# Other starting addresses in SBUF for the matmul operands of a fused hypergraph-convolution kernel

## The chip, the cores and the metric

The kernel runs on one NeuronCore of a Trainium2 chip. The metric is the device time of one execution in microseconds (us); lower is better. A time given in ns is marked. TensorE (PE in the profile) multiplies matrices: one operand is loaded into the array (the stationary operand, a row of "PEld"), the other is streamed past it (the moving operand, a row of "PE"). VectorE (DVE), ScalarE (ACT) and GpSimd (POOL) do the element-wise work, SyncE (SP) issues the DMAs.

## What is computed

`x` is 32 samples of 256 x 256, `adj` 32 matrices of 256 x 256, all fp32. `hypergraph_conv` is applied twice with a ReLU and a layer norm between, and the sum with the input is normalised once more:

```python
def hypergraph_conv(x, adj, W, b):
    H = (adj != 0).astype(x.dtype)
    w = adj.reshape(N, -1)[:, :C]
    xw = jnp.einsum('ncd,hd->nch', x, W)
    Dn = jnp.einsum('nce,ne->nc', H, w)
    Dn = jnp.where(Dn > 0, 1.0 / Dn, 0.0)
    Be = H.sum(axis=1)
    Be = jnp.where(Be > 0, 1.0 / Be, 0.0)
    m = Be[:, :, None] * jnp.einsum('nce,nch->neh', H, xw)
    out = Dn[:, :, None] * jnp.einsum('nce,neh->nch', H, m)
    return out + b

h = jax.nn.relu(hypergraph_conv(x, adj, W1, b1))
h = layer_norm(h, gamma, beta)
y = hypergraph_conv(h, adj, W2, b2)
out = _layernorm(x + (y + x))
```

W1 is 512 x 256 and W2 is 256 x 512.

## The kernel before

It is written by hand: every engine has a program of its own, and semaphores with constant or loop-dependent targets order them. Sample i is worked on in a **slot**; in one slot TensorE does, in this order (the lines are those of the profile):

1. `hidden` (L403, L408): z = p W1, 24 matmuls of 256 columns. Stationary `p_hi`/`p_lo`, moving `w1_hi`/`w1_lo`.
2. `aggregate_y` (L446, L451) for the sample before: 12 matmuls of 256 columns. Stationary `a_hi`/`a_lo`, moving `y_hi`/`y_lo`.
3. `build_a` (L370, L372) for the next sample: A = H B^-1 H^T, 8 matmuls of 258 and 256 columns. Stationary `ht`, moving `hb_hi`/`hb_lo`.
4. `transpose_r` (L417): 8 fp32 transposes of 128 columns. Stationary `r`, moving `ident`.
5. `aggregate_x` (L385, L390) for the next sample: 12 matmuls of 256 columns. Stationary `x_hi`/`x_lo`, moving `a_hi`/`a_lo`.
6. `project` (L429, L434): y = r W2, 24 matmuls of 256 columns. Stationary `r_hi`/`r_lo`, moving `w2_hi`/`w2_lo`.

Every fp32 product is made of three, with a high part in the reduced type fp32r and a low part that is the rest (`_hi`, `_lo`); the other engines make these parts (for example L953 and L691 those of r, L1056 and L1071 those of the scaled H). There is one weight load for each matmul, also where two in a row have the same stationary operand. The order of TensorE's instructions is fixed by the program's text. A loop runs over most of the slots in pairs; slots 0 to 3 and the last ones are written out.

Where a tensor lies in SBUF is set by the order of the `sb(...)` calls alone: one after another along each partition, each rounded up to 32 bytes. The tensors named `fill...` are never read or written; they move what follows them by their own size. All operands of the matmuls are whole multiples of 512 bytes long, and each slice of them that a matmul reads starts at a multiple of 512 bytes from the tensor's start. So one number is enough for a tensor: its start modulo 512. Worked out from the shapes (the first tensor of the program lies at 128 modulo 512), before:

| operand | start modulo 512 | operand | start modulo 512 |
|---|---|---|---|
| `w1_hi`, `w1_lo` | 0 | `a_hi`, `a_lo` (both buffers) | 96 |
| `w2_hi`, `w2_lo` | 0 | `ht` | 96 |
| `hb_hi`, `hb_lo` | 32 | `ident`, `ident_b` | 128 |
| `y_hi`, `y_lo` | 32 | `x_hi`, `x_lo` | 160 |
| `p_hi`, `p_lo`, `r_hi`, `r_lo` | 64 | `r` and all that is declared after it | 160 |

Of the kernel before, what the change touches and what calls it, by code (L numbers as in the profile page):

```python
# [34 lines left out]
F32R = mybir.dt.float32r  # L35
# [3 lines left out]
P = 128  # L39
# [4 lines left out]
def hypergraph_resnorm_kernel(nc, x, adj, W1, b1, gamma, beta, W2, b2, out):  # L44
    N, C, DI = x.shape
    DH = W1.shape[0]
    DO = W2.shape[0]
    CT, ET, DT, HT_, OT = C // P, C // P, DI // P, DH // P, DO // P
# [6 lines left out]
    with ExitStack() as ctx:  # L55
        def sb(name, shape, dt=F32):
            return ctx.enter_context(nc.sbuf_tensor(name, shape, dt))
# [5 lines left out]
            return ctx.enter_context(nc.semaphore(name))  # L63


        ident = sb("ident", [P, P])
        ident_b = sb("ident_b", [P, P], BF16)
        eps = sb("eps", [P, 1])
        fill0 = sb("fill0", [P, 24])


        w1_hi = sb("w1_hi", [P, DT, DH], F32R)
        w1_lo = sb("w1_lo", [P, DT, DH], F32R)
        w2_hi = sb("w2_hi", [P, HT_, DO], F32R)
        w2_lo = sb("w2_lo", [P, HT_, DO], F32R)
        fill32 = sb("fill32", [P, 8])
        hb_hi = sb("hb_hi", [P, ET, 2 * C], F32R)
        hb_lo = sb("hb_lo", [P, ET, C], F32R)
        y_hi = sb("y_hi", [P, CT, DO], F32R)
        y_lo = sb("y_lo", [P, CT, DO], F32R)  # L80
        fill64 = sb("fill64", [P, 8])
        p_hi = sb("p_hi", [P, DT, C], F32R)
        p_lo = sb("p_lo", [P, DT, C], F32R)
        r_hi = sb("r_hi", [P, HT_, C], F32R)
        r_lo = sb("r_lo", [P, HT_, C], F32R)
        fill96 = sb("fill96", [P, 8])
        a_hi = [sb(f"a_hi{j}", [P, CT, C], F32R) for j in range(2)]
        a_lo = [sb(f"a_lo{j}", [P, CT, C], F32R) for j in range(2)]
        ht = sb("ht", [P, ET, C], F32R)
        fill160 = sb("fill160", [P, 16])  # L90
        x_hi = sb("x_hi", [P, CT, DI], F32R)
        x_lo = sb("x_lo", [P, CT, DI], F32R)
        r = sb("r", [P, CT, DH])
# [1060 lines left out]
```

## Time and profile before

| | us |
|---|---|
| median of 3 runs (348.23 to 348.9) | 348.26 |
| the profiled execution | 349.21 |
| its span, first to last instruction | 347.3 |
| of it TensorE busy with matmuls | 333.0 |
| of it VectorE busy | 322.3 |
| one slot in the steady part | 10.09 |

The profile gives an instruction's start and its duration. A matmul's duration (0.28 us for 256 columns) holds the way through the array, and the next one starts long before it is over. What a matmul takes of TensorE's time is therefore the distance from its start to the start of the next, and that is read from the timeline: two rows, the difference of their starts, divided by the number of matmuls between them. The timeline's starts are rounded to 0.01 us, so a distance over 24 matmuls is good to about 0.5 ns for one matmul, and one over two to 5 ns.

### The profile page before, as it was taken

To read this page: it belongs to the slowest core of one execution; us is meant where nothing else is said; L and a number is where in the kernel's file an instruction comes from. 1 tells how busy PE (TensorE), PEld (TensorE's weight loads), DVE (VectorE), ACT (ScalarE), POOL (GpSimd) and SP (SyncE) were. 2 spreads that over 40 slices of the span, in tenths; PEclk is the share of its full clock that TensorE was granted. 3 is DMA by queue.
4 is the path that set the end of the run, shared out by engine and by line. 5 is a ranking of instruction groups with operands and counts; after the bars stand their busy time and mean duration, and the time that the engine had idled before them with its cause. 6 is when DMAs were issued, how large, how long until landed. Compare 5 with 4: busy or idle time off the path is not lost.

```text
span 347.3 us, 10535 instructions
## 1 busy us (share of the span) xinstructions
PE 333.0 (96%) x2866; PEld 330.3 (95%) x2866; DVE 322.3 (93%) x1083; ACT 250.2 (72%) x595; POOL 208.8 (60%) x260
## 2 busy tenths in 40 slices
PE   7699999999999999999999999999999999999972
PEld 6599999999999999999999999999999999999971
DVE  3788999999999999999999999999999999999984
ACT  5587567877777777777777877777787777778543
POOL 2257776555677655567775555677555667755420
PEclk9999999999999999999999999999999999999997
DMA  7612242232333222233322323332223333210002
GB/s 232 206 52 78 76 109 72 80 96 76 106 106 106 73 91 78 77 104 106 106 73 93 76 79 102 106 106 88 78 76 81 100 106 106 76 60 18 29 33 91
DMA packets 31582, 31.27 MB, mean 90 GB/s; under 512 B 17968, under 2 KB 18640, under 8 KB 31568
## 3 DMA queue, kind: packets, MB, share of 16 engines
q1 hardware_dynamic: 31568, 31.11, 30.9%
q8 instruction: 6, 0.10, 0.1%
q14 instruction: 8, 0.07, 0.1%
HBM read 18.78 MB, written 8.39 MB: 78 GB/s over the span
## 4 chain that ended last, share of the span: by engine, by line
PE 88%; DMA 3%; DVE 3%; SPq 1%; issue 1%; ACT 1%; POOL 1%; ACTq 0%; DVEq 0%; POOLq 0%
PE ys L429 16%; PE zr L403 16%; PE qs L446 8%; PE ps L385 8%; PE ys L434 8%; PE zr L408 8%; PE zr L417 8%; PE qs L451 4%; PE aps L370 4%; PE aps L372 4%; PE ps L390 4%; DMA beta_all<-in_L_gnn_beta_dram 3%; DVE r_lo L691 1%; POOL hb_hi L1056 1%; SPq L297 0%
## 5 line engine op out<-in xcount | busy, mean ns | idle before, releaser
L1056 POOL TENSOR_TENSOR hb_hi<-ht,edge_inv 128x512 fp32r<-128x512 f32 x31 | 32.3, 1041 | 104.0 <-DVE edge_inv L761 104.0
L948 ACT ACTIVATE r<-v 128x512 f32<-128x512 f32 x64 | 40.5, 632 | 41.1 <-DVE v L609 41.1
L403 PE MATMUL zr<-w_hi,p_hi 128*128 128x256 f32 x256 | 64.5, 277 | 1.6 <-DVE w_lo L548 1.6
L403 PE MATMUL zr<-w_lo,p_hi 128*128 128x256 f32 x256 | 64.4, 276 | 0.0
L429 PE MATMUL ys<-w_hi,r_hi 128*128 128x256 f32 x256 | 61.5, 277 | 0.5 <-ACT r_hi L953 0.5
L429 PE MATMUL ys<-w_lo,r_hi 128*128 128x256 f32 x256 | 61.3, 276 | 0.0
L1049 POOL TENSOR_TENSOR y_lo<-y,y_hi 128x256 fp32r<-128x256 f32 x64 | 47.7, 763 | 11.6 <-ACT y_hi L942 11.6
L609 DVE SCALAR_TENSOR_TENSOR v<-zr,node_inv,b_all 128x512 f32<-128x512 f32 x64 | 47.7, 745 | 3.8 <-PE zr L408 2.0
L408 PE MATMUL zr<-w_hi,p_lo 128*128 128x256 f32 x256 | 50.2, 278 | 0.0
L1079 POOL TENSOR_TENSOR x_lo<-x_in,x_hi 128x512 fp32r<-128x512 f32 x32 | 46.8, 1461 | 5.1 <-DVE hb_lo L572 5.1
L403 PEld LDWEIGHTS zr<-w_hi,p_hi 128*128 128x128 f32 x256 | 48.1, 188 | 1.7 <-issue 1.7
L429 PEld LDWEIGHTS ys<-w_hi,r_hi 128*128 128x128 f32 x256 | 48.2, 188 | 0.8 <-issue 0.8
L403 PEld LDWEIGHTS zr<-w_lo,p_hi 128*128 128x128 f32 x256 | 48.1, 188 | 0.0
L429 PEld LDWEIGHTS ys<-w_lo,r_hi 128*128 128x128 f32 x256 | 48.1, 188 | 0.0
L615 DVE BATCH_NORM_STATS2 st<-r 128x6 f32<-128x512 f32 x64 | 43.9, 687 | 3.0
L1088 POOL TENSOR_TENSOR res<-x,b_all 128x512 f32<-128x512 f32 x32 | 41.4, 1293 | 6.6 <-DMA b_all<-in_L_gnn_b_dram 6.6
L942 ACT CAST y_hi<-y 128x256 fp32r<-128x256 f32 x64 | 26.0, 407 | 26.1 <-DVE y L710 26.1
L691 DVE TENSOR_TENSOR r_lo<-zr,r_hi 128x512 fp32r<-128x512 f32 x64 | 42.1, 659 | 0.0
L953 ACT CAST r_hi<-zr 128x512 fp32r<-128x512 f32 x64 | 34.4, 591 | 9.1 <-PE zr L417 9.1
L434 PE MATMUL ys<-w_hi,r_lo 128*128 128x256 f32 x256 | 39.7, 277 | 0.1
L408 PEld LDWEIGHTS zr<-w_hi,p_lo 128*128 128x128 f32 x256 | 38.5, 188 | 0.1
L739 DVE TENSOR_SCALAR h<-adj_in 128x512 bf16<-128x512 f32 x32 | 32.7, 1022 | 5.0 <-DMA adj_in<-in_adj_dram 5.0
(92 smaller groups left out, 984.4 us busy)
## 6 DMA issues: line engine op xcount, KB each, us to landing
adj_in<-in_adj_dram SPq DMA_DIRECT2D x32, 256.0 KB, 2.8
x_in<-in_x_dram SPq DMA_DIRECT2D x32, 256.0 KB, 2.6
out_dram<-out_sb SPq DMA_DIRECT2D x32, 256.0 KB, 2.0
w_in<-in_L_gnn_W_dram SPq DMA_DIRECT2D x2, 512.0 KB, 5.1
h_cols<-h SPq DMA_TRANSPOSE x30, 2.9
gamma_all<-in_L_gnn_gamma_dram SPq DMA_DIRECT2D x1, 256.0 KB, 7.0
b_all<-in_L_gnn_b_dram SPq DMA_DIRECT2D x1, 256.0 KB, 7.2
beta_all<-in_L_gnn_beta_dram SPq DMA_DIRECT2D x1, 256.0 KB, 9.8
```

Of the source, the lines that this page charges most:

```text
L403: pe.matmul(z_ps[t][:, cols], p_hi[:, k, at], w[:, k, cols], start=(k == 0 and w is w1_hi), stop=False)
L408: ins = pe.matmul(z_ps[t][:, cols], p_lo[:, k, at], w1_hi[:, k, cols], start=False, stop=(k == DT - 1))
L429: pe.matmul(y_ps[t], r_hi[:, k, at], w[:, k, :], start=(k == 0 and w is w2_hi), stop=False)
L434: ins = pe.matmul(y_ps[t], r_lo[:, k, at], w2_hi[:, k, :], start=False, stop=(k == HT_ - 1))
L609: dve.scalar_tensor_tensor(v[:, t, :], z_ps[t][:, :], node_inv[j % 2][:, t:t + 1], b1_all[:, :], ALU.mult, ALU.add).then_inc(v_tile, 1)
L615: dve.bn_stats(st[:, t, :], r[:, t, :]).then_inc(st1_tile, 1)
L691: dve.tensor_tensor(r_lo[:, 2 * k:2 * k + 2, :], r_ps[k], r_hi[:, 2 * k:2 * k + 2, :].bitcast(F32), ALU.subtract).then_inc(r_lo_tile, 1)
L948: act.activation(r[:, t, :], v[:, t, :], ACT.Relu).then_inc(r_tile, 1)
L1049: pool.tensor_tensor(y_lo[:, t, :], y[:, t, :], y_hi[:, t, :].bitcast(F32), ALU.subtract).then_inc(y_lo_tile, 1)
L1056: pool.tensor_tensor(hb_hi[:, :, 0:C], ht[:, :, :].bitcast(F32), edge_inv[:, :].unsqueeze(2).broadcast_to([P, ET, C]), ALU.mult).then_inc( ...
L1079: pool.tensor_tensor(x_lo[:, :, :], x_in[j % 2][:, :, :], x_hi[:, :, :].bitcast(F32), ALU.subtract).then_inc(x_lo_done, 1)
L1088: pool.tensor_tensor(res[j % 2][:, :, :], x2[:, :, :], b2_all[:, :].unsqueeze(1).broadcast_to([P, CT, DO]), ALU.add).then_inc(res_done, 1)
```

## The change

The `sb(...)` calls stand in another order and the fillers have other sizes. Nothing else is changed: every engine has the same instructions in the same order with the same waits, with line numbers that are higher by 4.

```diff
+        fill_i = sb("fill_i", [P, 112])
         ident = sb("ident", [P, P])
         ident_b = sb("ident_b", [P, P], BF16)
         eps = sb("eps", [P, 1])
-        fill0 = sb("fill0", [P, 24])
+        fill0 = sb("fill0", [P, 40])
 
 
         w1_hi = sb("w1_hi", [P, DT, DH], F32R)
         w1_lo = sb("w1_lo", [P, DT, DH], F32R)
-        w2_hi = sb("w2_hi", [P, HT_, DO], F32R)
-        w2_lo = sb("w2_lo", [P, HT_, DO], F32R)
         fill32 = sb("fill32", [P, 8])
         hb_hi = sb("hb_hi", [P, ET, 2 * C], F32R)
         hb_lo = sb("hb_lo", [P, ET, C], F32R)
+        fill96 = sb("fill96", [P, 16])
+        ht = sb("ht", [P, ET, C], F32R)
+        fill128 = sb("fill128", [P, 8])
+        w2_hi = sb("w2_hi", [P, HT_, DO], F32R)
+        w2_lo = sb("w2_lo", [P, HT_, DO], F32R)
+        fill160 = sb("fill160", [P, 8])
         y_hi = sb("y_hi", [P, CT, DO], F32R)
         y_lo = sb("y_lo", [P, CT, DO], F32R)
-        fill64 = sb("fill64", [P, 8])
+        fill192 = sb("fill192", [P, 8])
         p_hi = sb("p_hi", [P, DT, C], F32R)
         p_lo = sb("p_lo", [P, DT, C], F32R)
         r_hi = sb("r_hi", [P, HT_, C], F32R)
         r_lo = sb("r_lo", [P, HT_, C], F32R)
-        fill96 = sb("fill96", [P, 8])
+        fill224 = sb("fill224", [P, 8])
         a_hi = [sb(f"a_hi{j}", [P, CT, C], F32R) for j in range(2)]
         a_lo = [sb(f"a_lo{j}", [P, CT, C], F32R) for j in range(2)]
-        ht = sb("ht", [P, ET, C], F32R)
-        fill160 = sb("fill160", [P, 16])
+        fill288 = sb("fill288", [P, 16])
         x_hi = sb("x_hi", [P, CT, DI], F32R)
         x_lo = sb("x_lo", [P, CT, DI], F32R)
         r = sb("r", [P, CT, DH])
```

What it makes of the starts, all modulo 512, in the order in which TensorE uses the pairs:

| step | stationary before, after | moving before, after | stationary minus moving before, after |
|---|---|---|---|
| `hidden` | p 64, 192 | W1 0, 0 | 64, 192 |
| `aggregate_y` | A 96, 224 | y 32, 160 | 64, 64 |
| `build_a` | ht 96, 96 | hb 32, 32 | 64, 64 |
| `transpose_r` | r 160, 288 | ident 128, 64 | 32, 224 |
| `aggregate_x` | x 160, 288 | A 96, 224 | 64, 64 |
| `project` | r's halves 64, 192 | W2 0, 128 | 64, 64 |

All tensors declared after `r` go from 160 to 288 as well (the small ones behind them move by the same 128). Modulo 128 only `ident` and `ident_b` move (from 0 to 64); every other tensor that existed before keeps its start modulo 128. SBUF holds 640 bytes more in each partition.

## Rows read from the trace of the kernel before

**Rows 1.** The page: span, busy time by engine, granted clock, chain that ended last.
```profile
span 347.3 us, 10535 instructions
...
PE 333.0 (96%) x2866; PEld 330.3 (95%) x2866; DVE 322.3 (93%) x1083; ACT 250.2 (72%) x595; POOL 208.8 (60%) x260
...
PEclk9999999999999999999999999999999999999997
...
PE 88%; DMA 3%; DVE 3%; SPq 1%; issue 1%; ACT 1%; POOL 1%; ACTq 0%; DVEq 0%; POOLq 0%
```

**Rows 2.** Windows, one slot each: stretch, length, busy time (instructions) by engine, clock.
```profile
core 0: us, PE busy (x) PEld busy (x) DVE busy (x) ACT busy (x) POOL busy (x), PEclk, DMA share, GB/s
65.88:75.97 10.09, 10.09 (x90) 10.09 (x89) 9.87 (x34) 7.70 (x19) 6.54 (x9) 1.00 0.34 94
...
247.56:257.65 10.09, 10.09 (x90) 10.09 (x89) 9.87 (x34) 7.60 (x19) 6.55 (x9) 1.00 0.32 91
...
24.91:35.58 10.67, 10.57 (x91) 10.36 (x89) 9.59 (x34) 7.75 (x19) 7.64 (x10) 1.00 0.23 64
```

**Rows 3.** Waits of PE: the longest and the shortest of seven in all.
```profile
PE ys L458 <- POOL ident_b L1115: 1.9, 1, 1.9
...
PE aps L370 <- ACT hb_hi L891: 0.3, 1, 0.3
```

**Rows 4.** Timeline of PE, one slot: start, duration, line; first matmul of each step.
```profile
166.81 0.28 PE L403 MATMUL zr<-w_hi,p_hi 128*128 128x256 f32 x1
...
169.53 0.28 PE L446 MATMUL qs<-y_hi,a_hi 128*128 128x256 f32 x1
...
170.95 0.28 PE L370 MATMUL aps<-hb_hi,ht 128*128 128x258 f32 x1
...
171.90 1.04 PE L417 MATMUL zr<-ident,r 128*128 128x128 f32 x8
172.69 0.36 PE L385 MATMUL ps<-a_hi,x_hi 128*128 128x256 f32 x1
172.89 0.28 PE L385 MATMUL ps<-a_hi,x_lo 128*128 128x256 f32 x1
...
174.19 0.28 PE L429 MATMUL ys<-w_hi,r_hi 128*128 128x256 f32 x1
...
176.91 0.28 PE L403 MATMUL zr<-w_hi,p_hi 128*128 128x256 f32 x1
```

**Rows 5.** Timeline of PE from `project` of sample 0 to `aggregate_y` in slot 1.
```profile
23.61 0.28 PE L429 MATMUL ys<-w_lo,r_hi 128*128 128x256 f32 x1
...
24.91 0.28 PE L403 MATMUL zr<-w_hi,p_hi 128*128 128x256 f32 x1
...
27.74 0.28 PE L446 MATMUL qs<-y_hi,a_hi 128*128 128x256 f32 x1
```

**Rows 6.** Timeline of PE, the last `aggregate_y` of the run.
```profile
339.86 0.28 PE L446 MATMUL qs<-y_hi,a_hi 128*128 128x256 f32 x1
339.97 0.28 PE L446 MATMUL qs<-y_hi,a_lo 128*128 128x256 f32 x1
340.08 0.39 PE L451 MATMUL qs<-y_lo,a_hi 128*128 128x256 f32 x2
```

## The prediction

> **What bounds the kernel now.** I read the page first: TensorE is busy for 333.0 of 347.3 us, the chain that ended last is 88% TensorE, and the granted clock is at its full level of 2.4 GHz in all slices but the last [rows 1]. The reader should see that the busy share says little by itself, since a matmul's duration runs on into the next; what counts is whether TensorE ever waits. The view of waits answers that: seven waits, 1.9 to 0.3 us each, all of them in the start-up and in the tail [rows 3]. The windows then show the steady part: each slot is 10.09 us long and TensorE is busy for all of it; from 35.58 to 328.30 us there are 29 such slots (29 x 10.09 = 292.6), and before them slot 1 with 10.67 us [rows 2]. So five sixths of the time are TensorE's own stream, and a change can act there only through how far apart the matmuls start. VectorE is next: 9.87 us busy in a slot of 10.09 [rows 2], 0.22 us from being the bound.
>
> **How a slot divides.** From the timeline [rows 4], start to start:
> - `hidden`: 169.53 - 166.81 = 2.72 us for 24 matmuls, 113.3 ns each.
> - `aggregate_y`: 170.95 - 169.53 = 1.42 for 12, 118.3 each.
> - `build_a`: 171.90 - 170.95 = 0.95 for 8, 118.8 each.
> - `transpose_r` and the first matmul of `aggregate_x`: 172.89 - 171.90 = 0.99. If that first one takes 118, the 8 transposes of 128 columns take 109 each.
> - the other 11 of `aggregate_x`: 174.19 - 172.89 = 1.30, 118.2 each.
> - `project`: 176.91 - 174.19 = 2.72 for 24, 113.3 each.
>
> The sum is 10.10, the slot. So matmuls of the same 256 columns, with the same clock and no wait, run at two rates: 113.3 ns in `hidden` and `project`, about 118 in `aggregate_y`, `build_a` and `aggregate_x`. I call them the **quick and the slow rate**, 4.5 to 5 ns or 4% apart. That is the one thing through which an address could cost or save time here, and the change touches nothing else.
>
> **What sets the rate.** Two rows narrow it down. After the start-up, the last 11 matmuls of `project` and then all 24 of `hidden` ran at the slow rate: (24.91 - 23.61) / 11 = 118 and (27.74 - 24.91) / 24 = 117.9 ns [rows 5], with the very operands that run at 113.3 later [rows 4]. And the last `aggregate_y` has 339.86, 339.97, 340.08: 0.11 us each, the quick rate within the rounding [rows 6], with operands that take 118.3 in every steady slot. So a pair of addresses does not fix the rate. It looks like two ways of keeping step between the weight load for the next matmul and the stream of the current one, each of which holds until something disturbs it. In the steady part the rate turns slow where `hidden` hands over to `aggregate_y` (starts 0 and 64 to 32 and 96) and quick again where `aggregate_x` hands over to `project` (96 and 160 to 0 and 64). These are just the places where both operands go from a multiple of 64 to one that is 32 off it, and back.
>
> At this point the Trainium skill can be weighed. Its page "SBUF — State Buffer" (section "Who interferes with whom") says that TensorE has two independent read ports, one for the moving operand and one for weight loads, and never waits on anyone; "TensorE: Matmul & The Clock Gate" (section "Back-to-back issue gap") gives 262 cycles for 256 columns, 109 ns at 2.4 GHz. By these pages no address would matter and all 80 matmuls of a slot would run at one rate. The trace agrees on the waits but not on the rate (113.3 and 118 ns, rows 4), so I don't take "an address cannot matter" from the pages; for this change they would give the time of before.
>
> **The change part by part.**
> - *Instructions, order, waits*: the same on every engine. Cost nothing.
> - *`aggregate_y`, `aggregate_x`, `project`*: the distance between the two operands stays 64, both move by 128. Each stays what it was modulo 64 and 128: `aggregate_y` and `aggregate_x` 32 off a multiple of 64, `project` on one. If the handovers go by that, 0. The bounds: 48 matmuls of these steps could each trade 113.3 for 118 or back.
> - *`build_a`*: residues unchanged; only what runs before and after it sits elsewhere. 0; it shows the slow rate already, so the open side is a gain of at most 8 x (118.8 - 113.3) = 44 ns a slot.
> - *`hidden`*: the one step with long matmuls whose distance changes, 64 to 192, both still multiples of 64. The trace of before has no pair 192 apart. Bounds: the slow rate, + 24 x (118 - 113.3) = +0.113 us a slot, and the rate at which the transposes go (109 ns for one weight load and one stream), - 24 x 4.3 = -0.103. I take 0: the distance modulo 128 is as before, and the step's neighbours switch to the quick rate before it starts.
> - *`transpose_r`*: distance 32 to 224, and `ident` moves to 64. At 109 ns it is the lowest rate that the trace has, so it is open to the upper side: 8 x 4.5 = +0.036 us a slot. I take 0.
> - *The other engines*: their operands shift by 128 bytes together. Nothing in the trace shows an engine whose duration goes by its address; VectorE has 0.22 us of slack in a slot, ScalarE 2.4 and GpSimd 3.5 [rows 2], which would hide a few per cent. 0.
> - *Start-up and tail*: 36 matmuls at the slow rate in slots 0 and 1 [rows 5]. Which rate they get is set by a stall's end; at most -36 x 4.7 ns = -0.17 us, or as much the other way in the tail. 0.
>
> **The sum.** 0 on a profiled execution of 349.21 us (span 347.3), which itself stands 0.95 above the median of 348.26. So 348.3 us for the median.
>
> **The rivals.** All prices are per slot times 30 (29 steady slots and about one slot's worth of the others).
> 1. *Nothing depends on more than the start modulo 128* (the forecast): 348.3. For it: the two switches of rate fall on changes modulo 64, and they recur in every slot within 0.01 us. Against: two switches are few, and they would fit other rules too.
> 2. *The larger distance costs the quick rate* (slower). With p at 192 and W1 at 0, `hidden` falls to the slow rate and nothing brings it back until the next `project`: +0.113 x 30 = +3.4, 351.7. If `project` follows, since A hands over to r's halves at other absolute places, another +3.4, 355.1. It decides as soon as one of the 24 matmuls slips, since slot 1 shows that these operands, once slow, stay so for 35 matmuls [rows 5].
> 3. *Small losses*: the transposes leave their rate, 0.036 x 30 = +1.1, or `build_a` and the handovers grow by as much: 349.4.
> 4. *The handover from `hidden` no longer switches to the slow rate* (faster). A is now at 224 behind W1 at 0 instead of 96. The last rows of the run show that `aggregate_y` can run quick [rows 6]. If the quick rate holds through all of `aggregate_y`, `build_a` and `aggregate_x`: 12 x 5 + 8 x 5.5 + 12 x 4.9 = 0.163 us, the slot is 9.93 and VectorE's 9.87 is just under it: -4.9, 343.4. For one of the three steps alone: -1.3 to -1.8, about 346.7.
> 5. *`hidden` reaches the transposes' rate*: -0.103 x 30 = -3.1, 345.2.
>
> **How the numbers follow.** Forecast 0.46. Rival 2: 0.11 for `hidden` alone, 0.05 with `project`. Rival 3: 0.13. Rival 4: 0.07 whole, 0.14 for one step. Rival 5: 0.04. Slower by over 0.2% is 0.11 + 0.05 + 0.13 = 0.29, faster by over 0.2% is 0.07 + 0.14 + 0.04 = 0.25, the rest 0.46; 0.2%, 0.7 us, is about what a measurement of this kernel can tell from no change. The range takes in one step's gain (346.4) and `hidden`'s full loss with 0.1 us of spread (351.8); it leaves out 0.05 above and 0.11 below, and with the edges of the cases about 0.2. The part on which all this hangs is small in each matmul: 5 ns in 48 of the 80 matmuls of a slot are 2%.
>
> **What would show it right or wrong.** In the timeline of the changed kernel a slot's six distances are to be read again. Right: 2.72, 1.42, 0.95, 0.99, 1.30, 2.72, slots of 10.09 us, VectorE at 9.87. Rival 2 shows as 2.83 for `hidden` (and `project`), rival 3 as 1.03 or more from the first transpose to the second matmul of `aggregate_x`, rival 4 as 1.36 for `aggregate_y` or 0.91 for `build_a`, rival 5 as 2.62 for `hidden`. I would be wrong in the mechanism, whatever the time, if several distances move and cancel: then the rate goes by more of the address than its last seven bits. And if a wait of TensorE appears in the steady part, the placement acts through another engine.

## The result, and the profile after

| | before | changed |
|---|---|---|
| median of 10 runs each, us | 348.47 | 350.31 |
| lowest and highest | 348.23 to 349.94 | 349.47 to 351.12 |
| ratio, with 95% interval | 1 | 1.0036 (1.0023 to 1.005) |
| profiled execution, its span | 349.21, 347.3 | 349.63, 347.7 |
| a steady slot | 10.093 | 10.133 |

The changed kernel is slower by 0.36%, 0.8 to 1.7 us. The page of its profile looks as before [rows 1]:

```profile
span 347.7 us, 10535 instructions
...
PE 334.7 (96%) x2866; PEld 332.3 (96%) x2866; DVE 323.1 (93%) x1083; ACT 250.6 (72%) x595; POOL 208.5 (60%) x260
...
PEclk9999999999999999999999999999999999999998
```

The windows of two steady slots, in the columns of [rows 2], say what grew: TensorE is busy all the time in a slot that is 0.04 us longer, and VectorE has more room than it had.

```profile
65.09:75.22 10.13, 10.13 (x90) 10.13 (x89) 9.83 (x34) 7.71 (x19) 6.54 (x9) 1.00 0.36 94
247.49:257.62 10.13, 10.13 (x90) 10.13 (x89) 9.83 (x34) 7.62 (x19) 6.53 (x9) 1.00 0.33 91
```

The timeline of TensorE in one slot answers to [rows 4]; 169.94 is the seventh matmul of `aggregate_y`:

```profile
166.42 0.28 PE L407 MATMUL zr<-w_hi,p_hi 128*128 128x256 f32 x1
...
169.25 0.28 PE L450 MATMUL qs<-y_hi,a_hi 128*128 128x256 f32 x1
...
169.94 0.28 PE L450 MATMUL qs<-y_hi,a_hi 128*128 128x256 f32 x1
...
170.62 0.28 PE L374 MATMUL aps<-hb_hi,ht 128*128 128x258 f32 x1
...
171.56 1.04 PE L421 MATMUL zr<-ident,r 128*128 128x128 f32 x8
...
172.56 0.28 PE L389 MATMUL ps<-a_hi,x_lo 128*128 128x256 f32 x1
...
173.82 0.28 PE L433 MATMUL ys<-w_hi,r_hi 128*128 128x256 f32 x1
...
176.55 0.28 PE L407 MATMUL zr<-w_hi,p_hi 128*128 128x256 f32 x1
```

Start to start as before: `hidden` 2.83 us (it was 2.72), `aggregate_y` 1.37 (1.42), `build_a` 0.94 (0.95), transposes with the first of `aggregate_x` 1.00 (0.99), its rest 1.26 (1.30), `project` 2.73 (2.72). The last six matmuls of `aggregate_y` take (170.62 - 169.94) / 6 = 113 ns. So three steps changed their rate: `hidden` went from 113.3 to 118 ns for each matmul, `aggregate_y` and `aggregate_x` start near 118 and are at 113.3 after three to five matmuls. With the starts that the trace holds to the ns, the differences are +0.104, -0.040, -0.007, +0.002, -0.032 and +0.013, together +0.040 us. In 29 slots that is 1.16 us, which lies in the interval.

The two profiled executions differ by 0.4 us only, since their start-ups go the other way: slot 1 begins 24.91 us into the span before and 23.94 us into it in the changed kernel. Over all profiles of this document it begins between 23.8 and 25.2 us. The fastest executions of the two kernels, where such losses should be smallest, differ by 349.47 - 348.23 = 1.24 us, close to what the slots say.

### The profile page after: what moved, and what is told of

The parts are those of the page before. It is cut to its first block, busy times and chain, and to the rows that moved or that the text cites. A ratio compares the mean times of both kernels' runs of the same rounds, so it can differ in the third digit from the quotient of the medians.

```text
span 347.7 us, 10535 instructions
## 1 busy us (share of the span) xinstructions
PE 334.7 (96%) x2866; PEld 332.3 (96%) x2866; DVE 323.1 (93%) x1083; ACT 250.6 (72%) x595; POOL 208.5 (60%) x260
## 4 chain that ended last, share of the span: by engine, by line
PE 88%; DVE 5%; DMA 2%; issue 2%; ACT 1%; SPq 1%; POOL 1%; ACTq 0%; DVEq 0%; POOLq 0%
PE zr L407 16%; PE ys L433 16%; PE zr L412 8%; PE ys L438 8%; PE ps L389 8%; PE qs L450 8%; PE zr L421 8%; PE aps L374 4%; PE aps L376 4%; PE qs L455 4%; PE ps L394 4%; DMA adj_in<-in_adj_dram 2%; DVE r_lo L695 1%; DVE v L613 1%; ACT out_sb L980 0%
## 5 line engine op out<-in xcount | busy, mean ns | idle before, releaser
L407 PE MATMUL zr<-w_hi,p_hi 128*128 128x256 f32 x256 | 66.0, 279 | 1.3 <-DVE w_lo L552 1.3
L407 PE MATMUL zr<-w_lo,p_hi 128*128 128x256 f32 x256 | 65.8, 279 | 0.0
L1053 POOL TENSOR_TENSOR y_lo<-y,y_hi 128x256 fp32r<-128x256 f32 x64 | 47.0, 751 | 11.7 <-ACT y_hi L946 11.5
L412 PE MATMUL zr<-w_hi,p_lo 128*128 128x256 f32 x256 | 50.9, 280 | 0.0
L980 ACT ACTIVATE out_sb<-t_sb,shift,rstd 128x256 f32<-128x256 f32 x64 | 35.0, 594 | 2.2 <-DVE shift L680 2.0
```

Source lines behind the costliest of these rows:

```text
L407: pe.matmul(z_ps[t][:, cols], p_hi[:, k, at], w[:, k, cols], start=(k == 0 and w is w1_hi), stop=False)
L412: ins = pe.matmul(z_ps[t][:, cols], p_lo[:, k, at], w1_hi[:, k, cols], start=False, stop=(k == DT - 1))
L980: act.activation(out_sb[j % 2][:, t, :], t_sb[j % 2][:, t, :], ACT.Identity, bias=shift[:, t:t + 1], scale=rstd[:, CT + t:CT + t + 1]).the ...
L1053: pool.tensor_tensor(y_lo[:, t, :], y[:, t, :], y_hi[:, t, :].bitcast(F32), ALU.subtract).then_inc(y_lo_tile, 1)
```

## The experiments

All layouts are given by starts modulo 512; in the real kernels only the `sb(...)` calls and fillers differ. In a diff, `...` stands for lines left out, and the other fillers have new names only. "Distance" is the start of the stationary operand minus that of the moving one. By "quick" and "slow" I mean the rates of 113.3 and about 118 ns for one matmul. Each expectation names its theories with letters of its own: theory A is that a pair's rate goes by its distance alone, theory E that it is set by how the pair is entered.

### Only the distance of `hidden`, from both sides

The changed kernel with W1 128 bytes further:

```diff
-        fill0 = sb("fill0", [P, 40])
+        fill_1 = sb("fill_1", [P, 72])
         w1_hi = ...
         w1_lo = ...
-        fill32 = sb("fill32", [P, 8])
+        fill_2 = sb("fill_2", [P, 104])
```

> The changed kernel with W1 at 128 instead of 0, so that p (192) and W1 are 64 apart again and nothing else differs. Theory A (a matmul's rate goes by the distance of its two operands, and 192 is a slow distance): hidden returns to 2.72 us for 24 matmuls (113.3 ns each) from 2.83, aggregate_y (1.37) and aggregate_x stay as in the changed kernel, a slot of 10.13 becomes about 10.03. Rival B (what counts is where a step's operands stand after those of the step before, at the handover): hidden may stay at 2.83, and aggregate_y, which now follows another pair, may change its 1.37.

```profile
165.49 0.28 PE L405 MATMUL zr<-w_hi,p_hi 128*128 128x256 f32 x1
...
168.21 0.28 PE L448 MATMUL qs<-y_hi,a_hi 128*128 128x256 f32 x1
...
169.63 0.28 PE L372 MATMUL aps<-hb_hi,ht 128*128 128x258 f32 x1
```

And the kernel before with W1 at 384, which makes the distance 192 as in the changed one:

```diff
-        fill0 = sb("fill0", [P, 24])
+        fill_1 = sb("fill_1", [P, 120])
         w1_hi = ...
         w1_lo = ...
+        fill_2 = sb("fill_2", [P, 32])
```

> The kernel before with W1 at 384 instead of 0: p (64) minus W1 is 192 modulo 512, the distance of the changed kernel, all other tensors as before. Theory A: hidden goes from 2.72 to 2.83 us, and since it hands over at the slow rate, aggregate_y stays at 1.42 or relaxes as in the changed kernel to 1.37; slot 10.09 becomes 10.16 to 10.20. Rival B (the absolute place of W1 or the other tensors matters, not the distance): hidden stays at 2.72 and the slot at 10.09.

```profile
166.92 0.28 PE L402 MATMUL zr<-w_hi,p_hi 128*128 128x256 f32 x1
...
169.74 0.28 PE L445 MATMUL qs<-y_hi,a_hi 128*128 128x256 f32 x1
...
171.12 0.28 PE L369 MATMUL aps<-hb_hi,ht 128*128 128x258 f32 x1
```

`hidden` is 2.72 us in the first and 2.82 in the second: the distance decides it both ways. But theory A was wrong on the neighbour. Behind a quick `hidden`, `aggregate_y` takes 1.42 us, behind a slow one 1.37 (1.38 by the rounded rows), in both kernels, though its own operands were not touched in either. Slots: 10.080 us, where theory A had 10.03, and 10.167. So `aggregate_y` takes its rate from how it is entered, and undoing the loss of `hidden` takes back part of the gain behind it. One execution of each: 347.71 and 350.65 us, against 348.68 for one of the kernel before.

### All tensors moved together

```diff
+        fill_0 = sb("fill_0", [P, 32])
         ident = sb("ident", [P, P])
```

> The kernel before with every tensor moved by 128 bytes and all distances kept. Theory A and any other rule on distances alone: the slot stays at 10.09 with the six distances of before (2.72, 1.42, 0.95, 0.99, 1.30, 2.72). Rival C (absolute places modulo 512 matter, which would be why aggregate_y and aggregate_x became quicker with unchanged distances): aggregate_y falls to 1.37, aggregate_x to 1.27, project gains 0.01.

```profile
165.97 0.28 PE L402 MATMUL zr<-w_hi,p_hi 128*128 128x256 f32 x1
...
168.70 0.28 PE L445 MATMUL qs<-y_hi,a_hi 128*128 128x256 f32 x1
...
170.11 0.28 PE L369 MATMUL aps<-hb_hi,ht 128*128 128x258 f32 x1
...
176.07 0.28 PE L402 MATMUL zr<-w_hi,p_hi 128*128 128x256 f32 x1
```

2.73, 1.41 and a slot of 10.10 by these rounded rows, 10.093 to the ns: as before. Rival C falls; in the steady slots a shift of everything by 128 does nothing. One execution took 348.26 us against 348.68. Timed:

> The kernel before with all tensors 128 bytes further, timed: the same distances everywhere. If only distances between TensorE's operands count, ratio 1.000 within 0.1%. If absolute places cost something outside the steady slots, it lies off 1.

349.17 us against 348.46, ratio 1.0013 (0.9998 to 1.0028): not told apart from 1. Its profiled execution had a stretch of the start-up at the lower clock (0.84 granted on average from 13 to 24 us), which neither the profile of before nor that of changed shows:

```profile
PEclk9899999999999999999999999999999999999998
```

Slot 1 began 0.6 us later in it than in the other profile of this layout, and slots 4 and 5 took 10.18 and 10.96 us, in the second of which TensorE waited for `p_lo`: together 1.5 us, the whole difference of the two spans (348.0 and 346.5). The fastest of the 12 executions took 348.09 us, the fastest of before 348.03.

### The rate of a pair by its distance

Behind the last matmul of the kernel before, which is otherwise the same:

```diff
+            ...
+            def pair(m, s):
+                for _ in range(4):
+                    pe.transpose(warm_ps, ident[:, :], ident[:, :])
+                for w, count in zip(fixed, (8, 16)):
+                    for i in range(count):
+                        pe.matmul(ys[0][:, 0:256], w[:, s // 4:s // 4 + P], moving[:, m // 4:m // 4 + 256], ...)
+            for m in (0, 32):
+                for d in range(0, 512, 32):
+                    pair(m, m + d)
```

> The kernel before, and behind its last matmul 32 groups that only measure: 4 transposes, then 24 matmuls of 256 columns with the moving operand at 0 (groups 1 to 16) or 32 (17 to 32) modulo 512 and the stationary one 0, 32, ... 480 bytes further. The outputs are not touched. Theory A: each group settles at a rate of its own, 113.3 ns at distance 64 and about 118 at 192, and it does so with the moving operand at 0 and at 32 alike. Rival D (two rates that each hold until disturbed, whatever the distance): groups settle at 113.3 or 118 by how they are entered, and since all are entered through the same transposes, all show one rate. Lowest possible from the rows of before: 109.

Rows of the groups at distance 64, 192 and 320 with the moving operand at 0, and at 192 with it at 32; the row behind each is that of the next transposes:

```profile
347.24 3.01 PE L542 MATMUL ys<-w_hi,w_lo 128*128 128x256 f32 x24
350.09 0.60 PE L539 MATMUL ys<-ident 128*128 128x128 f32 x4
...
360.29 3.08 PE L542 MATMUL ys<-w_hi,w_lo 128*128 128x256 f32 x24
363.20 0.60 PE L539 MATMUL ys<-ident 128*128 128x128 f32 x4
...
373.37 3.01 PE L542 MATMUL ys<-w_hi,w_lo 128*128 128x256 f32 x24
376.22 0.60 PE L539 MATMUL ys<-ident 128*128 128x128 f32 x4
...
412.60 2.97 PE L542 MATMUL ys<-w_hi,w_lo 128*128 128x256 f32 x24
415.41 0.60 PE L539 MATMUL ys<-ident 128*128 128x128 f32 x4
```

24 matmuls in 2.85, 2.91, 2.85 and 2.81 us, entry included. The mean of 13 matmuls near the end of each group, from the starts to the ns:

| distance | 0 | 32 | 64 | 96 | 128 | 160 | 192 | 224 |
|---|---|---|---|---|---|---|---|---|
| moving at 0 | 120.0 | 118.5 | 113.3 | 117.2 | 118.3 | 120.4 | 117.8 | 116.5 |
| the same, distance + 256 | 120.0 | 118.5 | 113.3 | 117.2 | 118.3 | 120.4 | 117.8 | 116.6 |
| moving at 32 | 120.0 | 118.4 | 113.4 | 118.3 | 118.9 | 119.7 | 113.3 | 116.6 |
| the same, distance + 256 | 120.0 | 118.4 | 113.4 | 118.8 | 119.1 | 120.4 | 117.8 | 116.9 |

With the moving operand at 0 the pattern repeats after 256 bytes to 0.1 ns. With it at 32 it does to 0.7 ns, but for 192 and 448, one of which ran quick and the other slow. Distance 64 is quick in all four groups here, and 192 is quick or slow: theory A is right on 64 and wrong on 192. Rival D's single rate for all groups did not come. The price of a bad distance is between 3 and 7 ns for each matmul.

### One pair, entered in 16 ways

The same frame, with 16 matmuls at another distance straight ahead of 24 at distance d, no transposes:

```diff
+            ...
+            for d in range(0, 256, 32):
+                for m in (0, 96):
+                    for e in range(0, 256, 32):
+                        stream(first, m + e, m, 16)
+                        stream(settle, d, 0, 8)
+                        stream(last, d, 0, 16)
```

> The kernel before, and behind it 128 groups that only measure: 16 matmuls at one of eight distances (0 to 224), with the moving operand at 0 or 96, and straight behind them 24 matmuls at distance d with the moving operand at 0, for d = 0, 32, ... 224. If a distance has one rate whatever comes before: all 16 entries of one d settle alike, 64 at 113.3 ns and the others at 116.5 to 120 as in the run with 32 pairs. If a distance can hold more than one rate: the 16 entries of 64, and of 192, divide between 113.3 and 117.8 ns, and the others don't reach 113.3.

The row `ys<-w_hi` is the last 16 matmuls of a group. Two groups at distance 64, then two at 192:

```profile
494.91 2.05 PE L539 MATMUL ys<-w_hi 128*128 128x256 f32 x16
496.79 1.46 PE L539 MATMUL ys<-w_hi,w_lo 128*128 128x256 f32 x11
...
513.74 1.99 PE L539 MATMUL ys<-w_hi 128*128 128x256 f32 x16
515.56 0.64 PE L539 MATMUL ys<-w_hi,w_lo 128*128 128x256 f32 x4
...
796.82 1.98 PE L539 MATMUL ys<-w_hi 128*128 128x256 f32 x16
798.63 1.59 PE L539 MATMUL ys<-w_hi,w_lo 128*128 128x256 f32 x12
...
815.21 2.05 PE L539 MATMUL ys<-w_hi 128*128 128x256 f32 x16
817.10 3.02 PE L539 MATMUL ys<-w_hi,w_lo 128*128 128x256 f32 x24
```

1.88 and 1.82 us for 16 at distance 64, 1.81 and 1.89 at 192. Of 16 entries, distance 64 settled at 113.3 ns in 10 and at 117.8 in 6; distance 192 at 113.3 in 4 and at 117.8 in 12; no other distance reached 113.3 (0 and 160 always 120.0, 32 and 128 118 to 119, 96 117 to 120, 224 116.4 to 117.0, and 117.8 twice). The two distances that can be quick hold two rates, and what ran before decides between them. Whether the 16 matmuls straight ahead are enough to decide is not shown: each entry ran once, and those that settled alike stand in rows (at distance 64 four slow, ten quick, two slow; at 192 four quick, twelve slow).

### The slot without the other engines, and the change in parts

> The kernel before, and behind its last matmul the 88 matmuls of a slot twice over for each of 39 layouts, without waits and without the other engines: first the four layouts already run (before, changed, changed with W1 at 128, before with W1 at 384), then one group of operands at a time moved by 32 to 224 bytes from the layout of before (A with y and x; H with its scaled half; the identity; r; W2 with r's halves). Outputs are not touched. Theory E: the first four reproduce the slots of the real kernels (10.09, 10.13, 10.08, 10.17 us), since the rate comes from TensorE's own two operand streams; and among the others some slots are shorter, where a handover leaves the quick rate alone, down to at most 9.93 if all three slow steps are quick. Rival G (the other engines' traffic sets which rate is taken): the first four do not reproduce the real slots.

> The kernel before and behind it, as in the run with 39 layouts, the bare stream of a slot twice over for each of 134 layouts. The first six take the change apart: p, r's halves and W2 moved by 128 (this is what makes hidden's distance 192); the same with A, y and x moved too; the same with r; the first with r alone; A, y, x and r without the halves; the same with the identity at 64. If the loss is the distance of hidden and the rest is gained at the entries: every layout with hidden at distance 192 has hidden at 2.83 us and a slot of 10.13 to 10.17, and the two without it have hidden at 2.72 and slots of 10.03 to 10.08. If the rivals of the prediction that add up step by step held, the six would be sums of the parts. The other 128 combine A, y and x moved by 64 or 128 with eight places of H and of r: the best single moves so far give 10.06, and a slot in which aggregate_y and aggregate_x are both quick behind a quick hidden would be 10.02 to 10.03.

Both put the 88 matmuls of a slot, twice for each layout, behind the kernel before (a **bare stream**); the number is the second of the two, in us:

```
layout                                          bare stream   real kernel
before                                             10.093       10.093
changed                                            10.133       10.133
changed, W1 at 128                                 10.080       10.080
before, W1 at 384                                  10.166       10.167
before, identity at 64                             10.107       10.093 and 10.107 by turns
halves and W2 + 128 (hidden's distance 192)        10.260
  the same, and y, A, x + 128                      10.174
  the same, and r + 128                            10.146
halves and W2 + 128, and r + 128                   10.231
y, A, x and r + 128, without the halves            10.227       10.227
  the same, identity at 64                         10.214
y, A, x + 64, r at 192 modulo 256                  10.007       10.007
```

The bare streams reproduce every real slot to 1 ns, also those run later, with ScalarE, VectorE and GpSimd silent and the DMA engines busy for about 1% of the time or less. Rival G is out: the rate comes from TensorE's two operand streams alone. The streams also place each operand by its start modulo 256 only, in tensors that are not its own, so no more of the address than that counts in these slots. But one pass through a slot need not leave TensorE as it found it, and then the second number is not yet the layout's. Of the 134 layouts of the search, 57 repeat to 1 ns from the first pass to the second and 51 differ by over 20 ns. One layout, y, A and x 64 further, stood in both runs: its second pass took 10.060 us in one and 10.014 in the other. And with the identity at 64 the two passes took 10.093 and 10.107 us.

The parts don't add up: the halves alone cost 0.167, y, A and x give back 0.086 of it, r 0.028, the identity 0.013. Two of the four layouts with `hidden` at distance 192, at 10.260 and 10.231, lie well above the 10.13 to 10.17 that I expected. And my expectation for the change without the halves, 10.03 to 10.08, was wrong by 0.15 us, though all distances of 256-column matmuls are 64 there. That layout was run as a real kernel, the one before with y at 160, A at 224, x and r at 288:

```diff
+        fill_4 = sb("fill_4", [P, 32])
         y_hi, y_lo = ...
-        fill64 = sb("fill64", [P, 8])
+        fill_5 = sb("fill_5", [P, 104])
         ...
-        fill96 = sb("fill96", [P, 8])
+        fill_7 = sb("fill_7", [P, 40])
         ...
+        fill_8 = sb("fill_8", [P, 96])
         ...
-        fill160 = sb("fill160", [P, 16])
+        fill_9 = sb("fill_9", [P, 48])
```

> The change without the part that makes hidden's distance 192: y, A, x and r moved by 128 as in the changed kernel, p, r's halves, W2 and the identity where they were. In every step of a slot the two operands of a 256-column matmul are 64 apart. In the bare streams this layout ran at the slow rate in hidden and project too (slot 10.227 us), but it was entered from a layout with both slow; with r left alone and entered from quick slots it had 10.073. If a slow state at distance 64 holds through whole slots of the real kernel, and the start-up leaves it in that state: slot 10.21 to 10.23, 352 us or more. If the start-up leaves it in the quick state: slot 10.03 to 10.08, about 347.5. If a pair at distance 64 is always quick after a few matmuls: also the latter.

```profile
108.16 0.28 PE L403 MATMUL zr<-w_hi,p_hi 128*128 128x256 f32 x1
...
110.99 0.28 PE L446 MATMUL qs<-y_hi,a_hi 128*128 128x256 f32 x1
...
115.56 0.28 PE L429 MATMUL ys<-w_hi,r_hi 128*128 128x256 f32 x1
...
118.39 0.28 PE L403 MATMUL zr<-w_hi,p_hi 128*128 128x256 f32 x1
```

`hidden` 2.83 and `project` 2.83 us: both slow, with the operands at the distances and places where they were quick before. They were not slow from the start. `hidden` ran quick in slot 2 (2.72 us) and once more behind a stall in slot 5; both times `project` behind it was slow, and then the next `hidden`.

One run, 356.69 us against 349.44; 29 x 0.134 = 3.9 us of it is the slot. Three slots took 11.13 us, 0.9 more than the others, which is 2.7 us: VectorE is busy for 10.84 us in each of them and for 9.86 in a usual slot, and TensorE's starts are further apart from the end of `build_a` to the middle of `aggregate_x`. `hidden` and `project` stayed slow behind these stalls. Slot 5 took 11.0 us (0.8 more), with a late transfer. The start-up had a stretch at the lower clock (0.84 granted from 14 to 25 us), but it counts for little beside the profile of before: of the 7.6 us between the two spans, 7.2 are in the 29 slots.

```profile
14.00:25.00 11.00, 11.00 (x83) 11.00 (x84) 9.23 (x27) 8.83 (x23) 5.89 (x5) 0.84 0.26 87
```

### The identity alone

```diff
+        fill_0 = sb("fill_0", [P, 112])
         ident = sb("ident", [P, P])
         ...
-        fill0 = sb("fill0", [P, 24])
+        fill_1 = sb("fill_1", [P, 40])
```

> The kernel before with the identity at 64 instead of 128 modulo 512, nothing else moved. In the changed kernel and in the one with W1 at 128 aggregate_x settled at the quick rate although its own two operands kept their distance of 64; in the two kernels with the identity at 32 below r it did not. Theory E (the rate of a pair at distance 64 is set by how it is entered, and for aggregate_x the entry is the last transpose): the 11 later matmuls of aggregate_x take 1.264 us instead of 1.296, project pays an entry of its own (2.733 instead of 2.720), a slot is 10.07 to 10.08. Rival F (aggregate_x became quicker since A and x moved by 128): all six distances stay those of before, slot 10.09.

```profile
172.07 0.28 PE L384 MATMUL ps<-a_hi,x_lo 128*128 128x256 f32 x1
...
173.37 0.28 PE L428 MATMUL ys<-w_hi,r_hi 128*128 128x256 f32 x1
...
176.10 0.28 PE L402 MATMUL zr<-w_hi,p_hi 128*128 128x256 f32 x1
```

`aggregate_x` stays at 1.30 us: a miss. In this slot `project` takes 2.74 us to the ns (2.73 by the rounded rows) and the slot 10.107, but in the next one 2.72 and 10.093, as before, and so on by turns through all 29 slots, as in the two passes of the bare stream. The identity alone makes `project`'s entry longer in every other slot and nothing quicker. The bare stream uses the same addresses in both passes, so the two buffers of A are not needed for this; it looks like a state that lasts over a whole slot, through five steps that take the same time to 3 ns. One execution took 348.5 us against 348.74. In the bare streams moving r alone by 64 or by 128 does what I had put down to the identity: `aggregate_x` 1.265 and 1.264, slot 10.073 and 10.074. Moving y, A and x alone by 128, which is what rival F had in mind, leaves it at 1.295 there.

### Timed: W1 at 128, and the best layout of the search

> The changed kernel with W1 at 128, now timed. Its slot was 10.080 us against 10.133 of the changed kernel and 10.093 of before. If the distance of hidden is the whole of the loss: 0.013 x 29 = 0.4 us below the kernel before, ratio 0.998 to 1.000, and about 2 us below the changed kernel. If the changed kernel loses also through the rest of its placement (start-up, tail): above the kernel before.

348.37 us against 348.46, ratio 0.9997 (0.9979 to 1.0015). The loss of 0.36% is gone, though the 0.4 us that the slot promised can't be told from zero by the medians. The fastest executions are 347.49 and 348.03 us.

The best layout is the kernel before with y at 96, A at 160, x at 224 and r at 448:

```diff
+        fill_4 = sb("fill_4", [P, 16])
         y_hi, y_lo = ...
-        fill64 = sb("fill64", [P, 8])
+        fill_5 = sb("fill_5", [P, 120])
         ...
-        fill96 = sb("fill96", [P, 8])
+        fill_7 = sb("fill_7", [P, 24])
         ...
+        fill_8 = sb("fill_8", [P, 112])
         ...
-        fill160 = sb("fill160", [P, 16])
+        fill_9 = sb("fill_9", [P, 32])
         ...
+        fill_r = sb("fill_r", [P, 56])
```

> The best layout of the search as a real kernel: the kernel before with y at 96, A at 160, x at 224 (each 64 further) and r at 448 (192 modulo 256). From its bare stream: hidden 2.73, aggregate_y 1.36, build_a 0.94, transposes with the first of aggregate_x 1.00, the rest 1.26, project 2.72, a slot of 10.007 us instead of 10.093. If TensorE's own streams set the steady slots: 29 x 0.087 = 2.5 us less than before, 345.9 us, ratio 0.993. If VectorE (9.87 busy in a slot) or another engine takes over at once: a slot of at least 10.03 and no more than 1.5 us.

```profile
164.66 0.28 PE L404 MATMUL zr<-w_hi,p_hi 128*128 128x256 f32 x1
...
167.39 0.28 PE L447 MATMUL qs<-y_hi,a_hi 128*128 128x256 f32 x1
...
168.75 0.28 PE L371 MATMUL aps<-hb_hi,ht 128*128 128x258 f32 x1
...
170.69 0.28 PE L386 MATMUL ps<-a_hi,x_lo 128*128 128x256 f32 x1
...
171.95 0.28 PE L430 MATMUL ys<-w_hi,r_hi 128*128 128x256 f32 x1
...
174.67 0.28 PE L404 MATMUL zr<-w_hi,p_hi 128*128 128x256 f32 x1
```

2.73, 1.36, 1.26 and 2.72 us: every step of 256 columns but `build_a` at the quick rate, with one matmul of 123 ns at each of two handovers. 346.71 us against 348.46, ratio 0.9946 (0.9927 to 0.9966), faster than both kernels. The slots say 29 x 0.087 = 2.5 us; the medians differ by 1.75, with an interval of 1.2 to 2.5, and the fastest executions (345.70 and 348.03) by 2.3. VectorE did not take over: it is busy 9.79 us in this slot, less than the 9.87 of before.

```profile
164.66:174.67 10.01, 10.01 (x91) 10.01 (x90) 9.79 (x34) 7.58 (x19) 6.53 (x9) 1.00 0.32 92
```

## Why the prediction was right and where it failed

The time, 350.3, lies in the range of 346.4 to 351.8, but the likeliest case, no change at 348.3, did not come; slower had 0.29. The range held it because it was drawn wide enough for a `hidden` that loses its rate. The small size of the loss is luck: the mechanism of the forecast failed in `hidden`, and two gains that it had at nothing took back about two thirds of that. Step by step:

- *TensorE's stream bounds the steady slots, and start to start is the measure*: right. The bare streams give the slot to 1 ns.
- *Two rates that each hold until something disturbs them, so a pair of addresses doesn't fix the rate*: right for the distances that can be quick at all, and shown by 10 of 16 and 4 of 16 entries and by the real kernel with two slow steps at distance 64.
- *"I take 0: the distance modulo 128 is as before"* for `hidden`: this step failed. The period is 256 bytes; from 64 to 192 the step lost its quick rate, +0.104 us a slot where the bound said 0.113. That is rival 2, which had 0.11.
- *The residues modulo 64 at the handovers set the switches*: wrong. They are the same in before and changed, and the switches moved: `aggregate_y` goes quick behind a slow `hidden`.
- *`aggregate_y`, `aggregate_x`, `project`: 0*: -0.040, -0.032 and +0.013 us. I had the first two as rival 4, but as an alternative to rival 2. They came together, and the first because of it: W1 alone at distance 192 brings it. The second comes with the move of r: in the bare streams it appears when r moves by 128, with or without the rest of the change; no real kernel tried r alone. That is why 3.0 us of loss in `hidden` ended as 1.2.
- *`transpose_r` and `build_a`: 0*: +0.002 and -0.007 us, right.
- *Other engines: 0*: right in the steady slots of the changed kernel.
- The prediction said that it would be wrong in the mechanism, whatever the time, if several distances moved and cancelled. They moved and cancelled in part.
- With no other engine at work, a matmul takes 113.3 to 120.4 ns by where its operands lie. The Trainium skill ("SBUF — State Buffer", section "Who interferes with whom") gives TensorE two independent read ports; these runs show that this does not make its rate independent of the two addresses.

What stays open: the medians differ by 1.84 us, the slots explain 1.16, and the interval of the ratio begins at 0.8. The fastest executions differ by 1.24, so the rest is probably in the start-up and in single late slots, which cost 1.5 us in one of two profiles of the same layout; that was not tried by itself. Nor is it shown what makes an entry quick or slow: the runs give its outcome by layout, not a rule, and the state behind it can last longer than one step.

## What to carry to other kernels

Where TensorE streams without waiting, read start to start for each step: two steps of one shape at two rates mean that their operands' places in SBUF matter, here up to 6%. Start with the stationary operand 64 bytes (modulo 256) above the moving one: that distance can be quick, though two steps of one kernel were slow at it. And don't sum such prices step by step, since each step takes its state from what ran before: put the bare stream of the whole loop behind a kernel with offsets into tensors that are there anyway, try a hundred layouts in one run, and time the best as a kernel. Repeat each layout until its slot stays the same; two passes were too few for many of those here.

## What was not expected of the hardware

- The rate's period of 256 bytes, and two rates, 113.3 and 117.8 ns, at distances 64 and 192 alone.
- A state that lasts: with all distances of 256-column matmuls at 64, two steps ran slow in nearly every slot of a real kernel (10.227 us), and a stall of 0.7 us in the middle of one `hidden` put it back to the quick rate for that slot only. With the identity at 64, two lengths of slot, 10.093 and 10.107 us, took turns over the whole run.
- All other engines together do not move a steady slot by more than 1 ns: 10.093, 10.133, 10.080 us with and without them.
